# Where three early weight gathers stand in the gather queue of a mixture-of-experts layer on eight cores

## The chip, the cores and the metric

The kernel runs on all 8 cores of one Trainium2 chip, each core on its own 2048 of the 16384 tokens. The metric is device time in microseconds (us) of the slowest core, from one launch. Engine names: PE is TensorE (PEld its weight loads), DVE is VectorE, ACT is ScalarE, POOL is GpSimd, SP is SyncE. POOL and SP do hardly any arithmetic here: they issue the transfers.

## What is computed

One transformer layer: linear attention with a gated state, a layer norm, then a feed-forward layer with one shared expert and 8 routed ones of which each token takes 2, and a second layer norm. The attention is left out of this excerpt, since the change does not touch it.

```python
def _expert(x, Wg, Wu, Wd):
    return jax.nn.silu(x @ Wg.T) * (x @ Wu.T) @ Wd.T
shared = _expert(x, Wg_s, Wu_s, Wd_s)
probs = jax.nn.sigmoid(jnp.einsum('bsh,eh->bse', x, Wr) + rb)
scores, idx = jax.lax.top_k(probs, TOP_K)
cw = (jax.nn.one_hot(idx, E_ROUTED, dtype=x.dtype) * scores[..., None]).sum(-2)
out = shared
for e in range(E_ROUTED):
    out = out + cw[..., e:e + 1] * _expert(x, Wg[e], Wu[e], Wd[e])
```

The model width is 1024, an expert's hidden width 2048.

## The kernel before, in words

**Order of the work on one core.** Attention runs to about 520 us, the first half of the shared expert to 690 us, the routed experts to about 1612 us, then the second half of the shared expert, with the final sums and the second layer norm beside it, to the end.

**Blocks.** The core's tokens are gathered by expert into 23 blocks: 16 big ones of 256 rows and 7 small ones of 128 (`ORDER`). They run in 7 groups of three, big (A), small (B), big (C), and two more big ones at the end. In the program `b % 3` is 0 for A (the first block of a group), 1 for B (the middle block) and 2 for C (the third block). I call the groups g0 to g6, and C' the third block of the group before, A' the first block of the group after.

**Weights.** One expert's weights are cut into 6 pairs, each 128 partitions x 8192 elements, float32 in HBM and bfloat16 in SBUF (the transfer converts). Pairs 0 to 3 hold gate and up weights and are used one after the other by the four quarters of the gate/up matmuls (L736, function `gate_up`); pairs 4 and 5 hold the down weights (L747, `down_part`). Per block PE does gate/up with pairs 0, 1, 2, 3, then down with pairs 4, 5. ACT (L966) and DVE (L1265) make the hidden values behind it.

**Gathers.** POOL issues the weights of block b pair by pair as indirect gathers (L430, `gather_pair`), all on one DMA queue. Row numbers come from the routing. Where a block has the expert of the block before it, all row numbers lie out of bounds: the gather moves no weights but stands in the queue all the same, and its semaphore tells PE (`pair_ready`) that the pair is there. Each gather first waits, on POOL, until its buffer is free (`pair_free`), that is until the block before has used the pair. POOL runs its list in order, so a gather that waits holds up all behind it. The rows of tokens (L421, `gather_x`) go through the same queue, for block b+1 at the head of the list of block b. Results leave through another queue (SP, L361).

**Two sets for pairs 0 to 2.** Pairs 0, 1 and 2 have two buffers each (`ring` and `spare`), which alternate from group to group (`SLOT`); pairs 3 to 5 have one. So pairs 0 to 2 of the next group can be gathered while this group computes. I call these three early gathers n0, n1 and n2. The table `AHEAD` says where they stand: an entry `(b % 3, s): [(nb, ns)]` puts pair ns of block b+nb right behind pair s of block b. A's own list therefore has only pairs 3, 4 and 5.

Of the kernel before, what the change touches and what calls it, by code (L numbers as in the profile page):

```python
# [41 lines left out]
SLOT = [0] + [_g % 2 for _g in GRP] + [0]  # L42
NSP = 3
HST = 256
AHEAD = {(1, 1): [(2, 0)], (1, 2): [(2, 1)], (2, 1): [(1, 2)]}
XCOL = []
for _kind, _j in ORDER:
    XCOL.append(_j * (BIG // 128) if _kind == "b" else NBIG * (BIG // 128) + _j * (SMALL // 128))
# [25 lines left out]
def build_program():  # L74
# [155 lines left out]
    with stack:  # L230
# [161 lines left out]
        def _(gp):  # L392
# [34 lines left out]
            def gather_pair(b, s):  # L427
                pair_free(gp, b + 1, s)
                col = b * NPAIR + s
                gp.indirect_dma_start(  # L430
                    out=pair_buf(b + 1, s)[:], out_offset=None, in_=WALL[:],
                    in_offset=bass.IndirectOffsetOnAxis(idxw[:, col:col + 1], 0),
                    bounds_check=far_row, oob_is_err=False).then_inc(pair_sem(b + 1, s), 16)
# [19 lines left out]
            for b in range(1, NBLK):  # L453
                if b + 1 < NBLK:
                    gather_x(b + 1)
                for s in range(0 if b % 3 else NSP, NPAIR):
                    gather_pair(b, s)
                    for nb, ns in AHEAD.get((b % 3, s), ()):
                        if b + nb < NBLK:
# [1178 lines left out]
```

## Time and profile before

| | us |
|---|---|
| median of 3 runs (slowest core) | 1797.2 |
| lowest and highest of the 3 | 1796.62, 1805.1 |
| the profiled execution, its own time | 1804.15 |
| its span on the slowest core (core 5) | 1802.6 |
| its span on the fastest core (core 0) | 1748.5 |
| PE busy on core 5 | 1650.2 (92%) |
| POOL's gather queue, share of the 16 DMA engines' span | 54.6% |

The span is counted from the first to the last instruction of a core, and the profiled execution's own time is 1.55 us above the span of its slowest core. All times below are from the start of a core's span. "Granted clock" is TensorE's clock as a share of full speed. A line of the view of waits reads: who waited, for whom, us in total, number of waits, longest wait. A line of a timeline reads: start, length, engine, line, operation, tiles, count, and in brackets the idle time before it and what ended it.

### The profile page before, as it was taken

How to read it: one execution, taken by the hardware profiler on the slowest of the kernel's cores; microseconds unless marked ns; L12 is line 12 of the kernel's file. 1: busy time of each engine (PE TensorE's matmuls, PEld its weight loads, DVE VectorE, ACT ScalarE, POOL GpSimd, SP SyncE). 2: the span in 40 equal slices, each digit the busy share in tenths (PEclk: the TensorE clock that was granted, in tenths of full speed). 3: DMA queues.
4: the chain of work that ended last, by engine and by line, in shares of the span. 5: the costliest groups of instructions: out<-in, count | busy, mean ns of one | idle time of the engine just before them, and what ended most of it. 6: DMA issues, size and time to landing. Idle time of an engine off the chain costs nothing.

```text
span 1802.6 us, 34860 instructions; the slowest of 8 cores (1748.5 to 1802.6 us)
## 1 busy us (share of the span) xinstructions
PE 1650.2 (92%) x13024; PEld 1059.0 (59%) x13024; DVE 666.9 (37%) x1322; ACT 421.0 (23%) x907; POOL 249.3 (14%) x273
## 2 busy tenths in 40 slices
PE   5999998989889999899797997997979989999896
PEld 2444554545444447677675775776758767764342
DVE  2445767676734412122121211221212112214676
ACT  2233454444422101111111111111111111211100
POOL 2000000000000001212112122121121221103232
PEclk9999999989989999999899999999999989999998
DMA  9955111111196856939769399396792984999974
GB/s 157 183 84 95 60 60 59 60 57 63 48 155 118 137 123 130 186 65 184 138 110 186 75 170 186 74 189 121 120 187 64 176 179 76 184 206 235 301 233 164
DMA packets 61538, 243.33 MB, mean 135 GB/s; under 512 B 17536, under 2 KB 21760, under 8 KB 54976
## 3 DMA queue, kind: packets, MB, share of 16 engines
q0 software_dynamic: 41360, 169.67, 54.6%
q1 hardware_dynamic: 20016, 71.43, 10.9%
q8 instruction: 111, 1.82, 0.4%
q14 instruction: 51, 0.42, 0.1%
HBM read 713.41 MB, written 47.71 MB: 422 GB/s over the span
## 4 chain that ended last, share of the span: by engine, by line
PE 69%; DMA 18%; DVE 6%; issue 4%; ACT 1%; POOL 1%; DVEq 0%; SPq 0%; ACTq 0%; POOLq 0%
PE PS L736 38%; DMA ring<-WALL,idxw 13%; PE PS L747 13%; PE PS L505 10%; PE PS L624 4%; DMA xp<-XPW 2%; DMA OUT<-xf 2%; PE PS L606 1%; PE PS L599 1%; DMA x1tf<-SA 1%; PE PS L775 1%; DVE bst L1154 1%; PE PS L690 0%; DMA xf<-X1F 0%; DVE sst L1213 0%
## 5 line engine op out<-in xcount | busy, mean ns | idle before, releaser
L736 PE MATMUL PS<-xgt,ring 128*128 128x256 bf16 (+1 forms) x3776 | 367.8, 262 | 63.3 <-DMA ring<-WALL,idxw 59.7
L1265 DVE TENSOR_TENSOR hbuf<-sg,PS 128x256 bf16<-128x256 bf16 (+2 forms) x432 | 184.2, 426 | 568.9 <-PE PS L736 555.0
L736 PEld LDWEIGHTS PS<-xgt,ring 128*128 128x128 bf16 x3776 | 332.0, 101 | 96.2 <-issue 64.8
L747 PE MATMUL PS<-ring,hbuf 128*128 128x512 bf16 x1760 | 384.1, 379 | 1.8 <-DVE xf L1474 1.8
L966 ACT ACTIVATE sg<-PS 128x256 bf16<-128x256 f32 (+2 forms) x432 | 167.3, 388 | 642.7 <-PE PS L736 575.1
L747 PEld LDWEIGHTS PS<-ring,hbuf 128*128 128x128 bf16 x1760 | 171.8, 98 | 204.4 <-issue 2.2
L736 PE MATMUL PS<-xb,ring 128*128 128x512 bf16 x1024 | 223.5, 381 | 6.9 <-DVE hbuf L1265 5.8
L736 PE MATMUL PS<-xgt,spare 128*128 128x256 bf16 (+1 forms) x2112 | 203.7, 258 | 6.3 <-DMA spare<-WALL,idxw 6.3
L430 POOL DMA_INDIRECT ring<-WALL,idxw x105 | 104.2, 993 | 749.7 <-PE PS L736 389.3
L736 PEld LDWEIGHTS PS<-xgt,spare 128*128 128x128 bf16 x2112 | 182.6, 98 | 26.4 <-issue 6.7
L736 PEld LDWEIGHTS PS<-xb,ring 128*128 128x128 bf16 x1024 | 100.1, 98 | 129.0 <-issue 10.5
L1502 DVE COPY xf<-PS 128x512 f32<-128x512 f32 x39 | 27.0, 691 | 249.9 <-PE PS L747 249.9
L1012 ACT ACTIVATE xf<-PS 128x512 f32<-128x512 f32 x39 | 23.3, 597 | 264.1 <-PE PS L747 264.1
L414 POOL DMA_DIRECT2D ring<-WSH x12 | 9.3, 780 | 527.6 <-PE PS L505 483.0
L857 ACT ACTIVATE eu<-PS 128x512 bf16<-128x512 f32 x96 | 58.9, 613 | 47.1 <-PE PS L505 47.1
L624 PE MATMUL PS<-wo,v 128*128 128x512 bf16 x256 | 65.4, 414 | 0.0
L505 PE MATMUL PS<-wk,xp 128*128 128x512 bf16 x256 | 59.2, 391 | 6.6 <-DMA wk<-WK 6.5
L505 PE MATMUL PS<-wq,xb 128*128 128x512 bf16 x256 | 60.8, 382 | 0.0
L505 PE MATMUL PS<-wv,xb 128*128 128x512 bf16 x256 | 60.5, 379 | 0.0
L505 PE MATMUL PS<-wk,xb 128*128 128x512 bf16 x256 | 59.7, 387 | 0.0
L858 ACT ACTIVATE eu<-PS 128x512 bf16<-128x512 f32 x96 | 59.1, 616 | 0.0
L505 PE MATMUL PS<-wv,xp 128*128 128x512 bf16 x256 | 57.5, 379 | 0.8 <-DMA wv<-WV 0.8
(215 smaller groups left out, 1202.2 us busy)
## 6 DMA issues: line engine op xcount, KB each, us to landing
ring<-WSH POOLq DMA_DIRECT2D x12, 2048.0 KB, 29.5
YS<-xf SPq DMA_DIRECT2D x39, 512.0 KB, 18.3
xf<-XR SPq DMA_DIRECT2D x16, 512.0 KB, 3.9
X1F<-xf SPq DMA_DIRECT2D x16, 512.0 KB, 2.6
xf<-X1F SPq DMA_DIRECT2D x16, 512.0 KB, 5.8
OUT<-xf SPq DMA_DIRECT2D x16, 512.0 KB, 7.3
xp<-XPW POOLq DMA_DIRECT2D x4, 1024.0 KB, 44.3
xb<-XW POOLq DMA_DIRECT2D x4, 1024.0 KB, 89.0
```

The costliest lines, as they stand in the source:

```text
L430: gp.indirect_dma_start(out=pair_buf(b + 1, s)[:], out_offset=None, in_=WALL[:], in_offset=bass.IndirectOffsetOnAxis(idxw[:, col:col + 1], 0),
L505: mm = te.matmul(out, xsrc(k), slab[:, k * 512:(k + 1) * 512], start=(k == 0), stop=(k == 7))
L599: mm = te.transpose(bank(6 + k // 4, (k % 4) * 128, (k % 4 + 1) * 128), xfs(i)[:, k * 128:(k + 1) * 128], idf)
L624: mm = te.matmul(pbank(i + 1, 6 + h), ytb[:, k * 128:(k + 1) * 128], wo[h][:, k * 512:(k + 1) * 512], start=(k == 0), stop=(k == 7))
L736: mm = te.matmul(bank(2 * up + c % 2, 0, n), pair_buf(seq, q)[:, up * 4096 + k * 512 + ii * 128:up * 4096 + k * 512 + (ii + 1) * 128], rhs ...
L747: mm = te.matmul(bank(4 + 2 * (c % 2) + oh), hbuf[:, ki * hst + c * 128:ki * hst + c * 128 + 128], ring[s][:, w0:w0 + 512], start=(ki == 0 ...
L857: local(sc.activation(e, src, AF.Exp, scale=scale))
L858: sc.activation(r, src, AF.Relu, scale=scale).then_inc(sig, 1)
L966: sc.activation(sg[:, (m % 2) * 512:(m % 2) * 512 + n], bank(m % 2, 0, n), AF.Silu).then_inc(s_sg, 1)
L1012: sc.activation(xfs(u)[:, 0:512], bank(4 + 2 * (c % 2)), AF.Copy).then_inc(s_ya, 1)
L1265: ve.tensor_tensor(hout, sg[:, (m % 2) * 512:(m % 2) * 512 + n], bank(2 + m % 2, 0, n), ALU.mult).then_inc(s_h, 1)
L1502: ve.tensor_copy(xfs(u)[:, 512:1024], bank(5 + 2 * (c % 2))).then_inc(s_yv, 1)
```

## The change

`AHEAD` gets other places. In the middle block pair 0 of the next group goes from behind pair 1 to behind pair 3, pair 1 of the next group from behind pair 2 to behind pair 5; in the third block pair 2 of the next group goes from behind pair 1 to behind pair 3.

```diff
-AHEAD = {(1, 1): [(2, 0)], (1, 2): [(2, 1)], (2, 1): [(1, 2)]}
+AHEAD = {(1, 3): [(2, 0)], (1, 5): [(2, 1)], (2, 3): [(1, 2)]}
```

The code that reads the table stays as it is:

```python
for s in range(0 if b % 3 else NSP, NPAIR):
    gather_pair(b, s)
    for nb, ns in AHEAD.get((b % 3, s), ()):
        if b + nb < NBLK:
            gather_pair(b + nb, ns)
        else:
            pair_free(gp, NBLK + 1, ns)
            shared_pair(ns)
```

PE, DVE, ACT and SP keep their instructions and their order. Only POOL's list moves. In these rows `spare`, `spare_82` and `spare_62` are the second buffers of pairs 0, 1 and 2, and `ring_63` to `ring_68` the ring buffers of pairs 0 to 5. POOL, the list of the middle block of g1 (whose own pairs 0 to 2 are in the spares, so that n0 and n1 go to `ring_63` and `ring_64`), before:

```order
L421 DMA xg<-XG,idxx 128x1024 x2
L430 DMA spare<-WALL,idxw 128x8192
L430 DMA spare_82<-WALL,idxw 128x8192
L430 DMA ring_63<-WALL,idxw 128x8192
L430 DMA spare_62<-WALL,idxw 128x8192
L430 DMA ring_64<-WALL,idxw 128x8192
L430 DMA ring_66<-WALL,idxw 128x8192
L430 DMA ring_67<-WALL,idxw 128x8192
L430 DMA ring_68<-WALL,idxw 128x8192
L421 DMA xg<-XG,idxx 128x1024 x2
```

The same stretch of POOL's list with the change:

```order
L421 DMA xg<-XG,idxx 128x1024 x2
L430 DMA spare<-WALL,idxw 128x8192
L430 DMA spare_82<-WALL,idxw 128x8192
L430 DMA spare_62<-WALL,idxw 128x8192
L430 DMA ring_66<-WALL,idxw 128x8192
L430 DMA ring_63<-WALL,idxw 128x8192
L430 DMA ring_67<-WALL,idxw 128x8192
L430 DMA ring_68<-WALL,idxw 128x8192
L430 DMA ring_64<-WALL,idxw 128x8192
L421 DMA xg<-XG,idxx 128x1024 x2
```

The block's own pairs 2 and 3 now stand ahead of both early gathers, pairs 4 and 5 between them, and the row gathers for A' still follow n1. POOL, the third block of the same group, before:

```order
L430 DMA spare<-WALL,idxw 128x8192
L430 DMA spare_82<-WALL,idxw 128x8192
L430 DMA ring_65<-WALL,idxw 128x8192
L430 DMA spare_62<-WALL,idxw 128x8192
L430 DMA ring_66<-WALL,idxw 128x8192
L430 DMA ring_67<-WALL,idxw 128x8192
L430 DMA ring_68<-WALL,idxw 128x8192
```

and with the change:

```order
L430 DMA spare<-WALL,idxw 128x8192
L430 DMA spare_82<-WALL,idxw 128x8192
L430 DMA spare_62<-WALL,idxw 128x8192
L430 DMA ring_66<-WALL,idxw 128x8192
L430 DMA ring_65<-WALL,idxw 128x8192
L430 DMA ring_67<-WALL,idxw 128x8192
L430 DMA ring_68<-WALL,idxw 128x8192
```

n2 (`ring_65`) has moved behind the block's own pairs 2 and 3.

## Rows read from the trace of the kernel before

**Rows 1.** The page, core 5: shares of the chain that ended last, by line.
```profile
PE PS L736 38%; DMA ring<-WALL,idxw 13%; PE PS L747 13%; PE PS L505 10%; PE PS L624 4%; DMA xp<-XPW 2%; DMA OUT<-xf 2%; PE PS L606 1%; PE PS L599 1%; DMA x1tf<-SA 1%; PE PS L775 1%; DVE bst L1154 1%; PE PS L690 0%; DMA xf<-X1F 0%; DVE sst L1213 0%
```
**Rows 2.** Chain in order of time, core 5: start, us, what.
```profile
837.30 35.48 DMA ring<-WALL,idxw
...
1437.14 34.59 DMA ring<-WALL,idxw
```
**Rows 3.** Waits of PE, core 5, 690 to 1660 us.
```profile
PE PS L736 <- DMA ring<-WALL,idxw: 59.7, 9, 9.8
PE PS L736 <- DMA spare<-WALL,idxw: 6.3, 3, 2.9
```
**Rows 4.** Timeline of PE, core 5, g1: down of A to the start of C.
```profile
836.38 13.98 PE L747 MATMUL PS<-ring,hbuf 128*128 128x512 bf16 x64
850.19 7.31 PE L736 MATMUL PS<-xgt,spare 128*128 128x128 bf16 x128
858.72 1.05 PE L736 MATMUL PS<-xgt,spare 128*128 128x128 bf16 x16 [1.22 <-DMA spare<-WALL,idxw]
...
873.02 5.31 PE L736 MATMUL PS<-xgt,ring 128*128 128x128 bf16 x64 [9.68 <-DMA ring<-WALL,idxw]
878.16 7.07 PE L747 MATMUL PS<-ring,hbuf 128*128 128x512 bf16 x32
885.07 15.88 PE L736 MATMUL PS<-xgt,spare 128*128 128x256 bf16 x144
```
**Rows 5.** Timeline of POOL, core 5, same stretch: when the gathers are issued.
```profile
795.10 0.99 POOL L430 DMA_INDIRECT ring<-WALL,idxw  x1 [26.62 <-PE PS L736]
...
831.57 0.99 POOL L430 DMA_INDIRECT ring<-WALL,idxw  x1 [0.27 <-issue]
837.30 0.99 POOL L430 DMA_INDIRECT ring<-WALL,idxw  x1 [4.74 <-PE PS L736]
...
851.13 0.99 POOL L430 DMA_INDIRECT ring<-WALL,idxw  x1 [5.79 <-PE PS L747]
...
854.85 1.00 POOL L430 DMA_INDIRECT spare<-WALL,idxw  x1 [0.27 <-PE PS L736]
```
**Rows 6.** L430, core 5, the one issue in 822.8 to 823.8 us: us to landing.
```profile
DMA to landing us min/median/max: 21.5/21.5/21.5
```
**Rows 7.** L430, core 5, the one issue in 824.1 to 825.1 us: us to landing.
```profile
DMA to landing us min/median/max: 33.3/33.3/33.3
```
**Rows 8.** L430, core 5, the one issue in 854.8 to 855.8 us: us to landing.
```profile
DMA to landing us min/median/max: 19.9/19.9/19.9
```
**Rows 9.** Busy time by stretch, core 5: last three are granted clock, DMA share, GB/s.
```profile
795.00:873.00 78.00, 67.13 (x597) 49.26 (x596) 14.31 (x34) 12.78 (x33) 18.76 (x19) 0.96 0.97 177
873.00:886.00 13.00, 12.98 (x105) 9.14 (x106) 1.75 (x5) 1.71 (x5) 1.98 (x2) 0.87 0.91 156
886.00:914.00 28.00, 28.00 (x266) 25.19 (x265) 7.07 (x17) 7.07 (x17) 1.95 (x2) 1.00 0.09 30
```
**Rows 10.** Timeline of PE, core 5, g0: pair 3 of the middle block.
```profile
753.23 5.36 PE L736 MATMUL PS<-xgt,ring 128*128 128x128 bf16 x64 [4.67 <-DMA ring<-WALL,idxw]
```
**Rows 11.** Waits of PE, core 3, 690 to 1620 us.
```profile
PE PS L736 <- DMA ring<-WALL,idxw: 37.6, 6, 9.0
```
**Rows 12.** Timeline of PE, core 3 in g6: pair 3 of the middle block.
```profile
1470.84 5.36 PE L736 MATMUL PS<-xgt,ring 128*128 128x128 bf16 x64 [2.32 <-DMA ring<-WALL,idxw]
```
**Rows 13.** Timeline of PE, core 1 in g5: pair 3 of the middle block.
```profile
1347.94 3.73 PE L736 MATMUL PS<-xgt,ring 128*128 128x128 bf16 x64 [1.86 <-DMA ring<-WALL,idxw]
```
**Rows 14.** Timeline of PE, core 0 in g5: first matmuls of B, down, first of C.
```profile
1303.75 3.29 PE L736 MATMUL PS<-xgt,spare 128*128 128x128 bf16 x56
...
1328.51 3.66 PE L736 MATMUL PS<-xgt,spare 128*128 128x256 bf16 x32
```
**Rows 15.** Spans and granted clock of the cores.
```profile
core 3: 1796.3 us, clock 0.973
...
core 5: 1802.6 us, clock 0.971
```

## The prediction
> **What bounds the kernel now.** I read the shares of the chain first. Gathers of expert weights hold 13% of core 5's span, as much as all down matmuls [rows 1], although PE is 92% busy. The chain in order of time says where: once in each group a gather issued for the ring lasts about 35 us, 35.48 in g1 and 34.59 in g6 [rows 2], seven in all. The waits of PE between 690 and 1660 us add up to 59.7 us on ring gathers and 6.3 us on spare ones [rows 3]: 66.0 us.
>
> The timeline of PE in g1 shows the place [rows 4]. B starts at 850.19. It waits 1.22 us for its pair 2 and 9.68 us for its pair 3, whose matmuls start at 873.02. C starts at 885.07, 34.9 us after B.
>
> POOL's timeline shows why [rows 5]. (B, 3) is issued at 837.30 and lands 35.48 us later, at 872.8. On core 5 all blocks of a group have the same expert, so this gather moves nothing. That can be seen ahead of it: (B, 1), issued at 822.9, lands after 21.5 us, at 844.4 [rows 6], when A's own pairs and the token rows are in. n0, issued at 824.1, lands after 33.3 us, at 857.5 [rows 7]. n1 is issued at 831.57, ahead of (B, 3), and takes the rest. So (B, 3) waits for n0 and n1 to pass, 2 MB each in bfloat16 for blocks that come 60 us later. The queue is full from 795 to 873 us (DMA share 0.97) and near idle from 886 to 914 (0.09) [rows 9]. Bandwidth is not short over the group; the order is wrong for PE.
>
> **The change, part by part.** No instruction is added or removed, so only waits change. I follow g1 of core 5.
>
> *Pairs 2 and 3 of B.* (B, 3) keeps its own condition (A's gate/up done) and its issue at 837.3, but only what landed by 844.4 is ahead of it. It lands near 844.5. PE wants it at 873.02 - 9.68 - 1.22 = 862.1. Both waits go: 10.9 us.
>
> *The clock.* The 64 matmuls behind the long wait take 5.31 us, while the 128 of pairs 0 and 1 take 7.31, or 3.65 for 64 [rows 4]: 1.7 us lost. The granted clock is 0.87 from 873 to 886, and 1.00 afterwards [rows 9]. That goes with the wait.
>
> *When PE is done with B.* 862.1 + 3.65 = 865.8 for gate/up, and down takes 885.07 - 878.16 = 6.9 us [rows 4]: 872.7.
>
> *What is late next: (C, 0).* n0 will be issued behind (B, 3), at about 838.6, and n1 behind (B, 5), issued at 851.13 [rows 5], so at about 852.4. The queue is still busy then, until 844.4 and 857.5, so the bytes pass in the same order and n1 still lands at 872.8. The rows of A' follow, then (C, 0), which moves nothing either. It is issued at 854.85 and lands after 19.9 us, at 874.75 [rows 5, 8]. PE starts 0.24 us after a landing (872.78 to 873.02 in rows 2 and 4): 875.0. So a new wait of 2.3 us stands ahead of C, where before there was none, and C starts 885.07 - 875.0 = 10.1 us earlier. The pairs are the same in every group; six groups (g1 to g6) give 61 us.
>
> *g0.* Its B waits 4.67 us, then needs 5.36 us for 64 matmuls [rows 10]: 4.67 + 1.7 = 6.4 us. POOL issues earlier there relative to PE's need and I expect no new wait.
>
> *The price of the new wait in clock.* The trace of before has no wait ahead of a C, so I bound it. On core 3 a wait of 2.32 us is followed by 64 matmuls in 5.36 us [rows 12], on core 1 one of 1.86 us by 3.73 [rows 13]. So the new waits cost 0 to 1.7 us each, 0 to 10 in all. 2.3 us lies nearest to the dear row, but the landing moves by a microsecond or so from group to group; I take 5.
>
> The Trainium skill (TensorE: Matmul & The Clock Gate, Part 1: The HAM clock gate) says that an idle TensorE falls back to 1.2 GHz and has to be busy again before it gets 2.4. By that alone every one of the six waits would be paid and the sum would be 5 us smaller; the 3.73 us on core 1 behind 1.86 us of wait shows that a short one can be free.
>
> *n0, n1, n2 later in POOL's list.* A' wants n0 and n1 about 43 us after C starts (rows 4: down of A 13.98, gate/up about 29), at 918, and they land at 857.5 and 872.8: nothing. n2 now waits for (C, 3), whose condition is B's gate/up, 865.8, so it is issued near 868, while the queue is busy until 874.75. Its landing stays: nothing. (B, 4) and (B, 5) stand behind n0 (857.5) and are wanted from 865.8: 8 us of cover. (C, 4) and (C, 5) stand behind n2 and are wanted only at the end of C's gate/up, near 904. If n0 came 8 us later, (B, 4) would become the wait. At the end of the routed blocks the same table places two shared pairs, one or two gathers later; I cost it at nothing, covered by block 22 (some 42 us).
>
> *SP and the other engines* keep their order, and ACT and DVE follow PE.
>
> **The sum.** 61 + 6.4 - 5 = 62 us on core 5. The profiled execution took 1804.15 us, span 1802.6 [rows 15], so 1742. The median of the runs shown is 7 us lower: 1735. Core 3 is the next in line with 1796.3 [rows 15]. It waits 37.6 us in six waits, up to 9.0 [rows 11]; with 1.7 us of slow clock for each it gains at least 48 and would stand at 1748, 1741 in the median's terms; if its groups behave like core 5's, 1735. So the cores come together, and the forecast is **1735 us**, 3.5% less.
>
> **The rivals.**
>
> *Rival 1: the cores now stay in step and the queue slows.* Before, cores drift apart by 54 us, and one may load while its neighbour does not. The g6 gather of core 5 is 0.9 us shorter than the one of g1 [rows 2], so the relief seen on core 5 is small; g1 itself, where all cores are in step, is the basis of my sum, which speaks against. If the 79.7 us from the issue at 795.10 to the landing at 874.75 [rows 5, 8] grow by 4%, C starts 3 us later in seven groups: 21 us, **1756**. Chance 0.15.
>
> The Trainium skill (HBM Reference, Specifications) says that the two cores of a pair share their memory's bandwidth, some 425 GB/s for one alone and 358 for each of two. By it a group's weights, read in float32, would have to take a fifth longer in step than alone, and the idle 28 us of the queue would still hold that.
>
> *Rival 2: hand-offs hide the new wait, or it is absent.* Core 0's B in g5 needs 24.8 us from its start to C's without waiting on a gather [rows 14]; 872.7 would become 875.0 and nothing is lost but the clock's 5 us. If instead n1 lands 2.3 us sooner, B to C is 22.5 us: six times 2.5 and the 5, **1715**. The queue's share of 0.97 speaks against the latter. Chance 0.07.
>
> *Rival 3: slower.* The wait moves from B to C and grows. Place: (C, 0) behind n1 and the rows of A'. n1 now is issued at 852.4 and not at 831.57. If a gather needs longer from issue to first byte than the 5.1 us of cover that n0's landing at 857.5 leaves, the queue runs dry and all behind it shifts. The change turns bad from the point where (C, 0) lands after 885, 10.3 us later than now. At 13 us later it costs 3 us in six groups: 18, **1815**. Against it: A's pair 3, issued at 795.10 into an empty queue, must load within what follows, and no row shows a start-up of over 10 us. Chance 0.03.
>
> *Rival 4: nothing.* The end of the kernel holds the time, and what the groups gain is lost there: **1797**. Against it: PE goes from block 22 into the second shared half, and 66 us of waits are PE's own. Chance 0.03.
>
> **How the numbers follow.** Forecast 0.72, rivals as given. The range takes in the clock (0 to 10 us), most of rival 1 and half of rival 2: **1719 to 1758**, with some 0.15 outside. A measurement of this kernel can tell about 0.5%, 9 us, from no change. Faster by more than that: 0.72 + 0.15 + 0.07 = 0.94. Same: 0.03. Slower: 0.03.
>
> **What would show it.** In core 5's g1: PE's wait ahead of B's pair 3 gone, (B, 3) landing some 7 us after its issue and not 35; from B's start to C's 25 us and not 34.9; a wait of 2 to 3 us ahead of C on (C, 0); n0 and n1 landing as far behind A's pair 3 as before; the spans of the cores within some 20 us, not 54. I am wrong if C's wait is over 5 us, if a wait shows ahead of B's down matmuls, or if the last 190 us of the span grow.

## The result, and the profile after

| | before | with the change |
|---|---|---|
| median of the slowest core, us | 1796.9 | 1771.7 |
| ratio, 95% interval | | 0.988 [0.984, 0.992] |
| the same on two other chips | | 0.991 [0.988, 0.994], 0.990 [0.987, 0.993] |

The kernel is some 25 us (1.2%) faster. The forecast was 62 us, and 1771.7 lies above its range. The times and ratios here and below are of executions in which no die ran at a lower granted clock than usual.

The spans of the cores with the change, from their view:

```profile
core 0: 1777.4 us, clock 0.976
core 1: 1777.4 us, clock 0.978
...
core 3: 1772.7 us, clock 0.977
...
core 5: 1748.4 us, clock 0.982
...
core 7: 1736.5 us, clock 0.985
```

Core 5 fell from 1802.6 [rows 15] to 1748.4, close to what was forecast for it. But core 0, the quickest before with 1748.5, now takes 1777.4 and sets the time. The spans lie 41 us apart, not within 20. So there are two things to explain: where core 5 lost part of its gain, and what made core 0 slower.

First the part that went as forecast. PE's timeline on core 5 in g1, the stretch of [rows 4]:

```profile
849.35 8.20 PE L736 MATMUL PS<-xgt,spare 128*128 128x128 bf16 x144
857.39 1.06 PE L775 MATMUL PS<-cbt,xg 128*128 128x128 bf16 x16
858.28 2.84 PE L736 MATMUL PS<-xgt,spare 128*128 128x128 bf16 x48
860.96 1.73 PE L736 MATMUL PS<-xgt,ring 128*128 128x128 bf16 x28
864.26 2.18 PE L736 MATMUL PS<-xgt,ring 128*128 128x128 bf16 x36 [1.58 <-issue]
866.28 7.07 PE L747 MATMUL PS<-ring,hbuf 128*128 128x512 bf16 x32
873.88 2.34 PE L736 MATMUL PS<-xgt,spare 128*128 128x256 bf16 x20 [0.52 <-DMA spare<-WALL,idxw]
```

The 9.68 us ahead of pair 3 are gone; its matmuls (the first with `ring`) follow pair 2 directly. C starts 24.5 us after B, where it was 34.9. The chain in order of time shows what ends the small wait ahead of C:

```profile
855.39 18.25 DMA spare<-WALL,idxw
873.64 0.24 issue
873.88 6.17 PE PS L736 x55
```

That is (C, 0), behind n1, landing at 873.64, as the prediction has it. But in the middle of pair 3, after 28 of its 64 matmuls, PE stops for 1.58 us and waits for nothing that the profile shows ("issue" in the views). I call this a pause. In g3 it is longer:

```profile
1079.56 1.06 PE L775 MATMUL PS<-cbt,xg 128*128 128x128 bf16 x16
1080.45 0.28 PE L736 MATMUL PS<-xgt,spare 128*128 128x128 bf16 x2
1084.03 4.35 PE L736 MATMUL PS<-xgt,spare 128*128 128x128 bf16 x46 [3.30 <-issue]
1088.22 3.74 PE L736 MATMUL PS<-xgt,ring 128*128 128x128 bf16 x64
```

Two matmuls of a sum of eight, then 3.30 us of nothing, then the rest. The program has no wait inside such a sum, so this is not data. The 46 matmuls behind it take 4.35 us where 48 took 2.84 in g1: the clock, too (granted 0.94 from 1071 to 1099). The waits of PE on core 5 from 690 to 1560 us and on core 0 from 690 to 1580:

```profile
PE PS L736 <- issue: 14.1, 6, 4.0
PE PS L775 <- issue: 4.7, 1, 4.7
PE PS L736 <- DMA ring<-WALL,idxw: 1.9, 1, 1.9
```

```profile
PE PS L736 <- issue: 13.9, 12, 3.9
PE PS L736 <- DVE hbuf L1265: 13.0, 12, 1.6
PE PS L775 <- issue: 2.5, 1, 2.5
```

Core 0 in the same stretch before:

```profile
PE PS L736 <- ACT sg L966: 9.7, 13, 0.9
PE PS L736 <- DMA ring<-WALL,idxw: 9.6, 3, 4.4
PE PS L736 <- DVE hbuf L1265: 4.5, 13, 1.4
PE PS L747 <- issue: 3.6, 1, 3.6
```

On core 5 the 66 us of waits on gathers [rows 3] became 1.9 us plus 0.5 us for a spare, and 18.8 us of waits on "issue" stand there, where it had 3.4 before. In its B's core 0 lost the 9.6 us on gathers and got some 12 us more on "issue". Its waits on ACT and DVE there are not new: 14.2 us before, 15.3 now.

The waits of PE from the start of B to the start of C, added up over the 7 groups and all 8 cores, in us:

| run | on gathers | on "issue" | on ACT and DVE |
|---|---|---|---|
| before | 282 | 49 | 59 |
| with the change | 4 | 139 | 63 |

The waits on ACT and DVE lie on cores 0 to 3, before (14 to 16 us on each) as with the change (14 to 17); cores 4 to 7 have at most 0.8. So the pauses were there before, too, and are now nearly three times as long; the hand-offs stayed as they were.

I worked the next table, too, out of the timelines of all cores: the mean time from the first matmul of B to the first of C over the 7 groups and the 4 cores of a die, and the mean length of the last part (from the first matmul behind block 22 to the end of the span) over 8 cores.

| run | B to C, cores 0 to 3 | B to C, cores 4 to 7 | last part |
|---|---|---|---|
| before | 30.9 | 31.7 | 185.1 |
| with the change | 29.2 | 25.7 | 193.1 |

The last part, where the forecast had nothing, is 8 us longer, and up to 17 on core 0 (183.2 before, 200.2 now) and core 1 (182.8, 200.1). For core 0 the whole account is: B to C 195.8 to 204.2 over its groups, last part +17.0, start of the groups +3.5, together 28.9 us, which is its 1777.4 - 1748.5. The two cores of a pair started their last part 22 to 35 us apart before and 0.2 to 9 us apart now.

### The profile page after: what moved, and what is told of

Same layout as the page of the kernel before. It is cut to its first block, busy times and chain, and to the rows that moved or that the text cites. A ratio compares the mean times of both kernels' runs of the same rounds, so it can differ in the third digit from the quotient of the medians.

```text
span 1777.4 us, 34860 instructions; the slowest of 8 cores (1736.5 to 1777.4 us)
## 1 busy us (share of the span) xinstructions
PE 1652.3 (93%) x13024; PEld 1055.4 (59%) x13024; DVE 666.5 (37%) x1322; ACT 420.4 (24%) x907; POOL 246.8 (14%) x273
## 4 chain that ended last, share of the span: by engine, by line
PE 77%; DMA 8%; DVE 6%; issue 5%; another core or an unknown queue 2%; ACT 1%; POOL 1%; DVEq 0%; ACTq 0%; SPq 0%; POOLq 0%
PE PS L736 40%; PE PS L747 19%; PE PS L505 10%; PE PS L624 4%; DMA xp<-XPW 2%; DMA OUT<-xf 2%; DMA ya<-YS,idxy 2%; PE PS L606 1%; PE PS L775 1%; DMA x1tf<-SA 1%; PE PS L599 1%; DMA YS<-xf 1%; DVE bst L1154 1%; DMA xf<-X1F 1%
## 5 line engine op out<-in xcount | busy, mean ns | idle before, releaser
L736 PE MATMUL PS<-xgt,ring 128*128 128x256 bf16 (+1 forms) x3776 | 361.3, 258 | 21.3 <-issue 13.3
L736 PEld LDWEIGHTS PS<-xgt,ring 128*128 128x128 bf16 x3776 | 324.2, 99 | 55.3 <-issue 24.1
L736 PE MATMUL PS<-xb,ring 128*128 128x512 bf16 x1024 | 227.5, 385 | 11.0 <-DVE hbuf L1265 9.8
L736 PE MATMUL PS<-xgt,spare 128*128 128x256 bf16 (+1 forms) x2112 | 209.3, 261 | 12.9 <-issue 5.0
L736 PEld LDWEIGHTS PS<-xgt,spare 128*128 128x128 bf16 x2112 | 186.7, 100 | 34.4 <-issue 14.6
L430 POOL DMA_INDIRECT ring<-WALL,idxw x105 | 104.2, 993 | 700.2 <-PE PS L736 352.5
```

What stands on the lines that cost most here:

```text
L430: gp.indirect_dma_start(out=pair_buf(b + 1, s)[:], out_offset=None, in_=WALL[:], in_offset=bass.IndirectOffsetOnAxis(idxw[:, col:col + 1], 0),
L736: mm = te.matmul(bank(2 * up + c % 2, 0, n), pair_buf(seq, q)[:, up * 4096 + k * 512 + ii * 128:up * 4096 + k * 512 + (ii + 1) * 128], rhs ...
```

## The experiments

Theory 1: PE's own instructions come through the DMA engines, and while the gather queue is full they come late. B is where PE takes them fastest, and before, it stood waiting for pair 3 there anyway. Theory 2: the pauses come from hand-offs between PE, ACT and DVE and do not hang on the queue. For the last part: theory P (the later place of the two shared pairs of block 22) against theory S (the two cores of a pair arrive together and share their memory).

**Only n0 and n1 moved.**

```diff
+AHEAD = {(1, 3): [(2, 0)], (1, 5): [(2, 1)], (2, 1): [(1, 2)]}
```

> Only n0 and n1 move (the middle block's entries), n2 stays behind pair 1 of the third block. All theories say that n2's place is worth nothing, since the queue reaches it at the same time either way: ratio to the kernel before within 0.5% of the whole change's 0.988, B to C 24 to 31 us as with the whole change. If n2's place were part of the gain, the ratio would be 0.993 or more.

Ratio 0.995 [0.991, 0.998]; B to C 26.5 us on cores 0 to 3 and 29.6 on cores 4 to 7. The two means together are 28.05, against 27.45 with the whole change. The ratio lies beyond the 0.993 that I had named for a part played by n2, but its interval reaches that of the change: such a part is neither shown nor excluded.

**Only n2 moved.**

```diff
+AHEAD = {(1, 1): [(2, 0)], (1, 2): [(2, 1)], (2, 3): [(1, 2)]}
```

> Only n2 moves. The queue reaches it at the same time either way, and the wait ahead of pair 3 of the middle block stays: ratio 1.0 within 0.4%, B to C 30 to 37 us on the cores that waited longest.

Ratio 0.998 [0.995, 1.000], as expected, and the long waits stayed: B to C takes 31 to 34 us in g1 to g5 on cores 5 and 7. So the shorter B comes with n0 and n1. By the ratios, though, n0 and n1 alone are worth some 0.5% and n2 alone 0.2%, and the whole change 1.2%; whether the rest is noise or needs both together is open.

**No weight bytes, in either order.** From block 3 on the gathers' bound is 0, so that their rows are out of bounds; the routed experts compute with whatever weights lie in the buffers. All waits and instructions stay.

```diff
-                    bounds_check=far_row, oob_is_err=False)
+                    bounds_check=near_row if b >= 3 else far_row, oob_is_err=False)
```

> The change's order, but from block 3 on the routed gathers move no weights (bound 0), so the queue is nearly empty from g1 on; the routed part computes with old weights. Theory 1 (PE's instruction blocks come late while the gather queue is full): no pauses of PE inside a run of matmuls in the middle block, B to C 22.4 us on cores 4 to 7. Theory 2 (ACT and DVE hand-offs, or something else that does not hang on the queue): B to C stays at 24 to 30 us, with waits of 2 to 4 us inside B.

> The order of before, without weight bytes from block 3 on (bound 0). If only the bytes ahead of the middle block's pair 3 made it wait, B to C is 22.1 us on one die and 25 to 29 on the other, as with the change's order without bytes. The last part takes 192 to 198 us, since the two cores of each pair reach it together, although the table is the one of before; if it takes 183 to 191, the table's later shared pairs are the cause of the longer last part.

Both orders give 22.1 us from B to C in every group of every core of one die (up to 22.3 in two places), the figure of 22.5 us from which the prediction worked. PE's timeline on core 0 with the change's order and no weights:

```profile
844.83 7.03 PE L737 MATMUL PS<-xgt,spare 128*128 128x128 bf16 x123
851.70 1.06 PE L776 MATMUL PS<-cbt,xg 128*128 128x128 bf16 x16
852.59 2.84 PE L737 MATMUL PS<-xgt,spare 128*128 128x128 bf16 x48
855.27 3.74 PE L737 MATMUL PS<-xgt,ring 128*128 128x128 bf16 x64
858.85 7.07 PE L748 MATMUL PS<-ring,hbuf 128*128 128x512 bf16 x32
865.75 4.42 PE L737 MATMUL PS<-xgt,spare 128*128 128x256 bf16 x39
```

Not one pause. Without the bytes the pauses go, so on this die they hang on the bytes, as theory 1 says; whether it is PE's instructions that are late is taken up at the end. The DMA share tells the two apart, 0.17 here from 844 to 867 us and 1.01 on core 5 with the change from 849 to 874:

```profile
844.00:867.00 23.00, 23.00 (x313) 19.10 (x311) 6.67 (x19) 6.36 (x20) 10.18 (x11) 1.00 0.17 48
```

```profile
849.00:874.00 25.00, 22.90 (x309) 18.48 (x308) 6.45 (x19) 6.55 (x19) 9.87 (x10) 1.00 1.01 197
```

The other die gives 27.1 and 25.5 us without any weights. Core 5 of the same run:

```profile
845.64 3.29 PE L737 MATMUL PS<-xgt,spare 128*128 128x128 bf16 x56
849.45 0.61 PE L737 MATMUL PS<-xgt,spare 128*128 128x128 bf16 x8 [0.52 <-issue]
851.70 0.61 PE L737 MATMUL PS<-xgt,spare 128*128 128x128 bf16 x8 [1.65 <-ACT sg L967]
853.28 5.81 PE L737 MATMUL PS<-xgt,spare 128*128 128x128 bf16 x72 [0.97 <-DVE hbuf L1266]
```

So theory 2 holds as well, for one die: there PE waits for ACT and DVE at the start of B whether weights move or not. It was cores 4 to 7 in this run and cores 0 to 3 before and with the change; the last section comes back to which die it is. As a whole the kernel still takes 1759.4 us in the change's order when no weights move from block 3 on, and 1743.2 in the order of before (one execution each). The run with the change's order and the end of before, shown further down, took 1752.9. The forecast of 1735 lay below all three, so even with no wait on a gather left in any B the kernel did not reach it.

**All three early gathers in the third block.** In block 22 the change's table stays.

```diff
+AHEAD = {(2, 3): [(1, 0), (1, 1), (1, 2)]}
+AHEAD_END = {(1, 3): [(2, 0)], (1, 5): [(2, 1)]}
```

> n0, n1 and n2 all stand behind pair 3 of the third block, so that the queue is nearly empty while the middle block runs and full during the third. Theory 1: B to C falls to 22.5 to 25 us on all cores, the pauses move to the big blocks, where PE takes instructions at half the rate, and cost less; the ratio is 0.975 to 0.985. Theory 2: B to C stays as with the change. A rival: pairs 4 and 5 of the next group come too late (they land some 40 us behind the third block's end), PE waits for them ahead of the down matmuls, and the ratio is 1.0 or above.

B to C is 22.1 us on one die and 24.7 on the other, with all weights moving: it is the bytes during B that matter. The pauses did not move to the big blocks, as I had expected; core 5 has 0.5 us of them in all. The ratio of theory 1 was missed, since the rival came true and took more back: 1.022 [1.014, 1.030]. PE on core 5 waits 67.8 us in 7 waits for pair 4, ahead of A's down matmuls:

```profile
908.50 7.15 PE L737 MATMUL PS<-xgt,ring 128*128 128x256 bf16 x64
926.52 15.63 PE L748 MATMUL PS<-ring,hbuf 128*128 128x512 bf16 x64 [10.87 <-DMA ring<-WALL,idxw]
```

**n0 behind pair 5 of the middle block, n1 and n2 in the third**, and the change itself on the same chip.

```diff
+AHEAD = {(1, 5): [(2, 0)], (2, 3): [(1, 1), (1, 2)]}
+AHEAD_END = {(1, 3): [(2, 0)], (1, 5): [(2, 1)]}
```

> n0 behind pair 5 of the middle block, n1 and n2 behind pair 3 of the third, so that the queue is empty for the first half of the middle block. Pairs 4 and 5 of the next group, which came 8 to 11 us late with all three in the third block, come one gather (14 us) earlier, so no wait ahead of the down matmuls. Theory 1 (PE's instruction blocks come late while the queue is full): B to C 22.1 to 24 us on the quick die and 24.5 to 27 on the other, ratio 0.980 to 0.985. Theory 2: B to C as with the change and ratio 0.988.

> The change itself once more, on the chip of the next kernels: ratio 0.988, between 0.984 and 0.992. In its profile one die has middle blocks of 26 to 31 us from B to C and the other of 23 to 28, and both cores of a pair enter the last part within 10 us of each other.

B to C 24.7 and 27.4 us, against 26.3 and 29.1 for the change: 1.6 us less per group, though 0.7 and 0.4 us above the upper ends that theory 1 gave. The ratios, 0.989 [0.985, 0.993] and 0.991 [0.988, 0.994], do not tell the two apart: the time was not better by as much as expected.

**The change with the shared pairs of block 22 where they were.**

```diff
-                    for nb, ns in AHEAD.get((b % 3, s), ()):
+                    for nb, ns in (AHEAD if b < NBLK - 1 else AHEAD_END).get((b % 3, s), ()):
+AHEAD_END = {(1, 1): [(2, 0)], (1, 2): [(2, 1)]}
```

> The three gathers move as in the change, but in block 22 the two shared pairs stand behind pairs 1 and 2, as before the change. The last part of the span (from the shared second half on) took 183 to 191 us before and 187 to 200 us with the change. If the later place of the shared pairs costs this, it comes back to 183 to 191 us and the ratio falls to some 0.982. If the cores being in step costs it (all read and write at once), it stays at 187 to 200 and the ratio at 0.988.

Ratio 0.989 [0.985, 0.992], last part 190.4 us: inside the ranges of both theories (183 to 191 and 187 to 200 us), 2.7 below the change and 5.3 above before.

**Only the end moved, and the end of before without weights.**

```diff
+AHEAD = {(1, 1): [(2, 0)], (1, 2): [(2, 1)], (2, 1): [(1, 2)]}
+AHEAD_END = {(1, 3): [(2, 0)], (1, 5): [(2, 1)]}
```

> The order of before, and only the two shared pairs of block 22 at the change's places (behind pairs 3 and 5). Theory P (their later place leaves more to move in the last part): the last part is 4 to 10 us longer than the 182 to 191 us of before, ratio 1.002 to 1.006. Theory S (the two cores of a pair reach the last part together and share their memory): pairs are 20 us or more apart here, so the last part stays at 182 to 191 us, and the ratio at 1.000.

> The change's order without weight bytes from block 3 on, but with the shared pairs of block 22 at the places of before. The two runs without weights so far had last parts of 192 to 198 us (change's table) and 182 to 187 (table of before), both with the cores of a pair in step. Theory P: 182 to 187 us here. If it stays at 192 to 198, something else of the order makes the last part longer.

| run | shared pairs | weights | last part |
|---|---|---|---|
| before | early | yes | 185.1 |
| only the end moved | late | yes | 188.1 |
| end of before | early | yes | 190.4 |
| the change | late | yes | 193.1 |
| order of before | early | no | 184.5 |
| change's order, end of before | early | no | 186.3 |
| change's order | late | no | 194.6 |
| n0 in the middle block, n1 and n2 in the third | late | yes | 192.8 |
| the same, end of before (the version with both tables, below) | early | yes | 186.4 |

Theory P is shown where no weights move: 194.6 against 186.3, one execution each, with nothing else changed, and no core of one overlaps with one of the other (192.4 to 198.3 against 180.9 to 190.4). With weights it is worth 3 us (before against the end alone, and again 2.7 within the change), or 6.4 in the last two rows, from two chips; the ratio of the end alone, 1.001 [0.998, 1.005], can't tell that from nothing. The other 5 us come with the groups moved as in the change. Theory S fits them, since "end of before" has the two cores of a pair within 4.4 us of each other and before had them 22 to 35 apart. But I had no kernel that changes only that. In the order of before without weights they were within 13 us of each other, too, at 184.5, and in the last row of the table 4 to 13 us, at 186.4. Theory S is not shown.

**Shared pair 3 behind the first gather of results.** My guess was that the first gather of results sets the last part: with the change it is issued 12 to 14 us into it, before 7 to 11. Its wait is for the last store of results. Core 1 with the change:

```profile
1578.40 12.08 DMA YS<-xf
...
1595.85 27.12 DMA ya<-YS,idxy
...
1627.30 14.70 DMA OUT<-xf
```

```diff
-            for s in range(2, 4):
-                pair_free(gp, NBLK + 1, s)
-                shared_pair(s)
+            pair_free(gp, NBLK + 1, 2)
+            shared_pair(2)
...
             gather_y(0)
+            pair_free(gp, NBLK + 1, 3)
+            shared_pair(3)
```

> The change, with shared pair 3 (2 MB) issued behind the first gather of results and not ahead of it. With the change that first gather is issued 12 to 14 us after the last part begins, since it waits for the last result store, which shares the DMA engines with shared pairs 2 and 3; before it was 7 to 11 us. Theory T (this store sets when the last part's sums can begin, and so its length): the first gather comes 3 to 8 us earlier and the last part takes 181 to 187 us and not 187 to 200; ratio 0.983 to 0.987. If the length of the last part hangs on how much the two cores of a pair move in it, and not on where it begins, it stays at 190 to 195 and the ratio at 0.990.

The guess was wrong. The first gather did come at 4.5 to 5.6 us, and the last part took 199.6 us, the longest of all; ratio 0.991 [0.988, 0.994]. Two megabytes more had to pass in the last part. An early start is worth nothing there if the bytes ahead of the later gathers grow, so what counts is what is left in the queue when the last part begins. That is an argument from this run and from theory P, not a measured law.

**Putting it together.**

```diff
+AHEAD = {(1, 5): [(2, 0)], (2, 3): [(1, 1), (1, 2)]}
+AHEAD_END = {(1, 1): [(2, 0)], (1, 2): [(2, 1)]}
```

> n0 behind pair 5 of the middle block, n1 and n2 behind pair 3 of the third, and the two shared pairs of block 22 where they stood before the change. Against the same kernel with the shared pairs later (0.9894) it is 3 to 8 us faster if their place costs what the two runs without weights differ by in the last part (184 and 195 us): ratio 0.985 to 0.988. If their place is worth nothing when weights move, the ratio stays 0.989.

> Both at once: n0 behind pair 5 of the middle block, n1 and n2 in the third block, shared pairs 0 and 1 as before the change, shared pair 3 behind the first gather of results. If theory 1 (instruction blocks late behind a full queue) and theory T hold and add up: B to C 22 to 27 us, the last part 180 to 186 us, ratio 0.978 to 0.983, the best of all. If not, 0.986 to 0.989.

> n0 behind pair 5 of the middle block, n1 and n2 in the third block, shared pairs as before, once more: ratio 0.982, within 0.976 to 0.988; against the change on the same chip 0.5% lower or more if theory 1 (instruction blocks late behind a full queue) and theory P both cost what the profiles show, equal if not.

> The change once more, as the comparison for the kernel ahead: ratio 0.988 to 0.991.

The version with both tables, run on two chips, has ratios 0.982 [0.976, 0.988], from two executions only, and 0.987 [0.983, 0.992]; the change on the second of these chips 0.990 [0.987, 0.993]. With shared pair 3 later as well it was 0.986 [0.983, 0.989], its last part 196.7 us where 180 to 186 had been expected. On the second chip B to C is 24.1 and 27.8 us (change: 25.7 and 28.2) and the last part 186.4 us (change: 192.0). That is 5.6 us in the last part and some 0.4 to 1.6 in each group, but the slowest core's time differs by 0.3% only, and the intervals overlap. The version is the best measured, its lead over the change not shown. In the B's of all cores its waits on "issue" add up to 54 us, not 139. Core 5 runs B without a pause in g1, though not in every group:

```profile
845.18 8.20 PE L737 MATMUL PS<-xgt,spare 128*128 128x128 bf16 x144
853.22 1.06 PE L776 MATMUL PS<-cbt,xg 128*128 128x128 bf16 x16
854.12 2.84 PE L737 MATMUL PS<-xgt,spare 128*128 128x128 bf16 x48
856.80 3.74 PE L737 MATMUL PS<-xgt,ring 128*128 128x128 bf16 x64
860.37 7.07 PE L748 MATMUL PS<-ring,hbuf 128*128 128x512 bf16 x32
867.28 7.91 PE L737 MATMUL PS<-xgt,spare 128*128 128x256 bf16 x71
```

## Why the prediction was wrong

**Pairs 2 and 3 of B**: right. Both waits went, but for 1 to 2 us on some cores, and n0 and n1 cost nothing by coming later in the groups.

**(C, 0) is late next**: right in g1 of core 5. It landed at 873.64 (874.75 forecast), 24.5 us from B to C where 24.8 was forecast.

**"PE is done with B at 872.7", and "the pairs are the same in every group"**: this is the step that failed. It took B's rate from [rows 4], where PE had stood for 9.68 us just before pair 3, as if nothing but the gathers could stop it. What else would have held it up in that time could not show there. Over the B's of all cores 278 us of waits on gathers went, and 90 us of pauses came. On core 5 g2, g3 and g5 took 27.9, 27.7 and 27.1 us, each with a pause of 3 to 4 us inside a sum; g1 to g6 gave 54 us and not 61. g0 gave 0.3 us and not 6.4: a pause of 4.7 us took the place of the wait of 4.67.

**Core 3 "if its groups behave like core 5's"**: they do not. One die has waits on ACT and DVE in B, some 2 us per group before as with the change, and B is 2.6 to 5 us longer there even with an empty queue. [Rows 14] showed them: 24.8 us from B to C on core 0 without a wait on a gather. I used that row as rival 2, where hand-offs "hide the new wait", and not as the floor of four cores that adds to everything else. Core 3 gained 23.6 us where at least 48 was given. Core 0 lost 8.4 us over its groups. Before, it had passed B of g4 to g6 in 24.8 to 25.6 us without a pause, though its DMA share was 0.95 to 0.99 there and its granted clock 1.00; with the change they take 27.1 to 31.2 us, at a clock of 0.89 to 0.94 and with pauses of 0.8 to 2.5 us. So a full queue alone does not make a pause. What decides it is open. The forecast followed the core that was slowest before; after it, the cores of the other die were.

**The end, "I cost it at nothing"**: wrong. The last part grew by 8.0 us, of which some 3 by the later shared pairs; the cause of the other 5 is open. The cover that I named, block 22, is no cover when the queue is full all the way into the last part (DMA share on core 0 with the change: 1.02 in block 22's last 40 us, 0.96 in the 23 us after it).

**Rival 1** (cores in step, queue slower) had the right event and the wrong place: the pairs of cores came together, but (C, 0) on core 5 landed in g1 where it had been expected; the time was lost in the pauses and in the last part. Rival 3 did not happen, and of rival 4, that the end takes back what the groups gain, only the 8 us of the last part did. **The clock**: the new waits ahead of C were mostly too short to lower it, 0.52 us in g1 with a granted clock of 1.00 from 872 to 886; the pauses inside B did lower it.

The sum for the slowest core: 62 us forecast for core 5, 54 measured; from core 5's new 1748.4 to the 1777.4 of cores 0 and 1 another 29, which is B to C (some 19 over seven groups) and the last part (some 9).

## What to carry to other kernels

A long wait hides whatever else would have held the engine at that place. Before it is priced as a gain, look for a core or a group that passes the place without the wait, and price its time there, for every die, since the slowest core can change. A queue kept full can cost more than its order: in this kernel PE's pauses came with it, and its instructions pass through the same DMA engines. And when the same table serves the body and the end of a kernel, price the end by itself.

## What was unexpected in the hardware

PE's pauses fit the arrival of its instructions. The trace lists the packets of the instruction queue (queue 8, 111 packets of 16384 bytes on core 5), and their ends stand shortly ahead of the ends of the pauses. Core 5 with the change, starts of the matmuls on both sides of a pause and the end of the packet between them, in us:

```
 743.29 ->  748.23   packet ends  746.88
 862.47 ->  864.26                863.08
 969.79 ->  973.98                972.58
1080.51 -> 1084.03               1082.71
1198.35 -> 1200.33               1198.87
1305.17 -> 1308.57               1307.07
```

PE goes on 1.2 to 1.5 us after its packet has ended. A seventh pause, 0.41 us ahead of 1093.66, follows a packet that ends at 1092.24. That the pauses go when few bytes move during B is shown by the three kernels without weights and by the one with all early gathers in the third block.

That the packets are late can be read as well. All 111 packets come in the same order in both kernels, so each can be compared with its counterpart on core 0 of the kernel with the change's order and no weights. The six above start when PE is 57, 63, 58, 91, 69 and 73 matmuls further on in its list than there. The packets themselves take as long in both, 0.93 and 1.01 us in the median. So it is their start that is late and not their transfer. With all early gathers in the third block the packets in B are 31 matmuls late at most on core 5, without a pause there over 0.5 us. Not every late packet brings a pause, though: with the change one starts 66 matmuls late at 1421.60 and PE runs on. No run changes the packets alone, so that the late packet stops PE is argued from these times and not shown.

The Trainium skill (Runtime: NRT & Kernel Launch, Instruction fetch mechanics) says that the sequencer fetches instructions in 16 KiB blocks through its own DMA queue and that this is mostly hidden. The size agrees with the packets here, 16384 bytes. With weights moving, seven of the 64 blocks on core 5 from 690 to 1560 us had a pause of 0.4 to 4.7 us behind them; the others were hidden here, too.

One die was slower in B by 2.6 to 5 us per group than the other in all runs with a nearly empty queue during B, with waits on ACT and DVE. The work itself is no slower there: in the kernel with the change's order and no weights an ACT instruction of B (`sg`) takes 277 ns and a DVE one (`hbuf`) 288 on cores of both dies; only the waits between them differ. Which die it is goes with the chip. The experiments ran on four chips, and in every profile the waits on ACT and DVE lie on the same die of the chip: on cores 4 to 7 on two of the chips (that of "only n0 and n1 moved" and that of "shared pair 3 later"), on cores 0 to 3 on the other two. A core of the other die has at most 1.8 us of them in all. Why is open.
